# Last unit and tail of a two-layer graph network: final norm of the last but one group moved forward and shared with ScalarE

## What was changed

In the last unit (k = 31) VectorE centres, scales and shifts three of the four samples of group 14 (two before), and GpSimd applies the affine of the fourth (before, of two, in the closing step). The contexts of that unit start one projection earlier. In the closing step VectorE makes group 14's residuals and final statistics before the layer norm of group 15. ScalarE makes the four applies of group 14's final norm and two of group 15's, by a scale and a bias (`fshift`) that VectorE computes; all six were VectorE's. Group 15 is written to `x_res` in place of `y_out`, and its two halves leave after VectorE's two and ScalarE's two applies.

```diff
+
+        def out_buf(g):
+            return x_res if g == NG - 1 else y_out
+
+        def on_dve(g):
+
+            return 2 * (g + 1) + (g >= NG - 2)
+
+        def norms(n):
+
+            return 2 * n - (n > NU - 2)
+
+        def on_pool(g):
+            return G * (g + 1) - on_dve(g)
...
                 if g is not None:
-                    sp.wait_ge(dve_out, 4 * (g + 1))
+                    if g == NG - 2:
+                        sp.wait_ge(act_out, 4)
+                    else:
+                        sp.wait_ge(dve_out, 4 * (g + 1))
                     sp.dma_start(out_g[g], y_out[:, :, :]).then_inc(d_out, 16)
-            for q in (0, 2):
-                sp.wait_ge(dve_out, 4 * (NG - 1) + q + 2)
-                sp.dma_start(out_g[NG - 1][:, q:q + 2, :], y_out[:, q:q + 2, :]).then_inc(d_out, 16)
+
+            z = out_buf(NG - 1)
+            sp.wait_ge(dve_out, 4 * (NG - 2) + 2)
+            sp.dma_start(out_g[NG - 1][:, 0:2, :], z[:, 0:2, :]).then_inc(d_out, 16)
+            sp.wait_ge(act_out, 6)
+            sp.dma_start(out_g[NG - 1][:, 2:4, :], z[:, 2:4, :]).then_inc(d_out, 16)
...
                     projection(1)
-                    projection(2)
-                    for q in range(KC):
+                    for q in range(G):
                         context(q)
-                        projection(3 + q)
-                    context(3)
+                        projection(2 + q)
...
                 def normalize(q):
-                    if q == 2:
+                    if q == 2 or k == NU - 1:
                         need(act, dve_shift, k)
                     nc.scalar.activation(c_sb[pb][:, q, 0:H], c_sb[pb][:, q, 0:H], ACT.Identity,
                                          bias=shift[:, q:q + 1], scale=gain[:, q:q + 1])\
                         .then_inc(act_norm, 1)
+
+                def final_apply(q, g):
+
+                    need(act, dve_fshift, g - (NG - 2) + 1)
+                    if g == NG - 2 and q == 0:
+                        act.wait_ge(d_out, 16 * (NG - 1))
+                    nc.scalar.activation(out_buf(g)[:, q, :], c_sb[unit_of(g, 1) % 2][:, q, 0:H], ACT.Identity,
+                                         bias=fshift[:, q:q + 1], scale=rstd[:, q:q + 1]).then_inc(act_out, 1)
...
                         n_high(0)
+                    else:
+                        v_high(2)
                     e_high(1)
                     if this:
                         n_high(1)
-                        n_high(2)
+                        for q in range(G):
+                            c_copy(q)
+                            n_high(2 + q)
+                        normalize(3)
+                        v_high(1)
                     else:
-                        v_high(2)
                         v_high(3)
-                    for q in range(G):
-                        c_copy(q)
-                        if this and q < KC:
-                            n_high(3 + q)
-                    if this:
-                        v_high(1)
-                    normalize(2)
-                    normalize(3)
+                        for q in range(G):
+                            c_copy(q)
+                        normalize(2)
+                        normalize(3)
+                        for q in range(G):
+                            final_apply(q, NG - 2)
+                        for q in (2, 3):
+                            final_apply(q, NG - 1)
...
                     need(dve, dve_den2, k)
-                    need(dve, act_norm, 2 * (k - 1))
+                    need(dve, act_norm, norms(k - 1))
...
                     c = c_sb[unit_of(g, 1) % 2][:, q, 0:H]
-                    need(dve, dve_za, 2 * g + q + 1)
+                    need(dve, dve_za, on_dve(g - 1) + q + 1)
...
                         need(dve, d_x[g % 2], x_loads(g + 2))
-                    if q < 2:
-                        need(dve, dve_z, 2 * g + q + 1)
+                    mine = on_dve(g) - on_dve(g - 1)
+                    if q < mine:
+                        need(dve, dve_z, on_dve(g - 1) + q + 1)
                     else:
-                        need(dve, pool_z, 2 * g + q - 1)
+                        need(dve, pool_z, on_pool(g - 1) + q - mine + 1)
...
                 def final_apply(q, g):
-                    if q == 0:
+                    if q == 0 and g < NG - 2:
                         need(dve, pool_rstd, g + 1)
                         need(dve, d_out, 16 * (g + 1))
-                    nc.vector.tensor_scalar(y_out[:, q, :], c_sb[unit_of(g, 1) % 2][:, q, 0:H],
+                    nc.vector.tensor_scalar(out_buf(g)[:, q, :], c_sb[unit_of(g, 1) % 2][:, q, 0:H],
                                             fmv[:, q, 0:1], rstd[:, q:q + 1], ALU.subtract, ALU.mult)\
                         .then_inc(dve_out, 1)
+
+                def final_shift(g):
+                    need(dve, pool_rstd, g + 1)
+                    need(dve, act_out, 4 * (g - NG + 2))
+                    nc.vector.scalar_tensor_tensor(fshift[:, :], fmv[:, :, 0], -1.0, rstd[:, :],
+                                                   ALU.mult, ALU.mult).then_inc(dve_fshift, 1)
...
                     dve.wait_ge(d_bias[1], 16)
-                if not after:
+                if k == NU - 1:
                     masked(0)
-                    if this:
-                        v_bias(0)
+                    v_bias(0)
                     masked(1)
-                    if this:
-                        for o in range(3):
-                            n_low(o)
-                        for q in range(KC):
-                            stats(q)
-                            n_low(3 + q)
-                        stats(3)
-                        aggregate()
-                        v_bias(1)
-                        centre(0)
-                        centre(1)
-                        layernorm_scalars()
-                    else:
-                        v_bias(2)
-                        v_bias(3)
-                        affine(0, final)
-                        affine(1, final)
-                        residual(0, final)
-                        residual(1, final)
-                        for q in range(G):
-                            stats(q)
-                        aggregate()
-                        centre(0)
-                        centre(1)
-                        layernorm_scalars()
-                        affine(0, normed)
-                        affine(1, normed)
-                        residual(2, final)
-                        residual(3, final)
-                        final_scalars(final)
-                        residual(0, normed)
-                        residual(1, normed)
-                        for q in range(G):
-                            final_apply(q, final)
-                        residual(2, normed)
-                        residual(3, normed)
-                        final_scalars(normed)
-                        for q in range(G):
-                            final_apply(q, normed)
+                    n_low(0)
+                    n_low(1)
+                    for q in range(KC):
+                        stats(q)
+                        n_low(2 + q)
+                    stats(3)
+                    aggregate()
+                    for q in range(KC):
+                        centre(q)
+                    n_low(5)
+                    layernorm_scalars()
+                    v_bias(1)
+                    for q in range(KC):
+                        affine(q, normed)
+                    return
+                if k == NU:
+                    masked(0)
+                    masked(1)
+                    v_bias(2)
+                    residual(0, final)
+                    residual(1, final)
+                    v_bias(3)
+                    residual(2, final)
+                    residual(3, final)
+                    final_scalars(final)
+                    for q in range(G):
+                        stats(q)
+                    aggregate()
+                    centre(0)
+                    centre(1)
+                    layernorm_scalars()
+                    affine(0, normed)
+                    affine(1, normed)
+                    final_shift(final)
+                    for q in range(G):
+                        residual(q, normed)
+                    final_scalars(normed)
+                    final_shift(normed)
+                    for q in range(2):
+                        final_apply(q, normed)
...
                     need(pool, dve_fvar, g + 1)
+                    if g == NG - 1:
+                        pool.wait_ge(act_out, 4)
...
                     n = unit_of(g, 1)
-                    need(pool, act_norm, 2 * n + q - 1)
+                    nth = q - G + on_pool(g) - on_pool(g - 1) + 1
+                    need(pool, act_norm, norms(n) + nth)
                     if g == 0 and q == 2:
                         pool.wait_ge(d_small, 16 * 4)
```

(39 more changed lines are left out.)

## The computation

```python
for l in range(L):                                    # L = 2
    m_left = einsum('bsh,oh->bso', h, W_left[l]); m_right = einsum('bsh,oh->bso', h, W_right[l])
    u_left = einsum('bih,bjh->bij', h, m_left) / sqrt(H); u_right = einsum('bih,bjh->bij', h, m_right) / sqrt(H)
    u = u_left * adj_tri + u_left * diag_mask + u_right * swapaxes(adj_tri, 1, 2)
    delta_exp_u = exp(u) * adj
    attention = delta_exp_u / (sum(delta_exp_u, axis=2, keepdims=True) + 1e-10)
    h_lin = einsum('bsh,oh->bso', h, W_lin[l]) + b_lin[l]
    z = matmul(attention, h_lin)
    h = relu((z - mean(z)) / (std(z, ddof=1) + 1e-3) * ln_a[l] + ln_b[l])
out = layernorm(x + h)                                # eps 1e-5, no affine
```

## Baseline

| | before |
|---|---|
| time, median of 3 runs | 876.26 us (876.06 to 876.56) |
| profiled execution: time / span | 875.26 us / 873.4 us |
| busy: TensorE / VectorE / ScalarE / GpSimd | 97% / 75% / 47% / 45% of the span |
| 845.9 to 874 us: TensorE / VectorE / ScalarE / GpSimd busy | 2.49 / 22.64 / 4.11 / 14.68 us |
| 845.9 to 874 us: granted TensorE clock | 0.60 |

### Its profile

One profiled execution on the slowest core, in us unless ns is written; L12 is line 12 of the kernel. 1 busy time (PEld: TensorE's weight loads), 2 busy tenths in 40 slices (PEclk: granted clock), 3 DMA queues, 4 the chain that ended last, 5 costly groups with the idle time before them and its releaser, 6 DMA issues.

```text
span 873.4 us, 13318 instructions
## 1 busy us (share of the span) xinstructions
PE 845.4 (97%) x4660; PEld 755.8 (87%) x4660; DVE 656.0 (75%) x1405; ACT 411.9 (47%) x764; POOL 392.4 (45%) x409
## 2 busy tenths in 40 slices
PE   8999999999999999999999999999999999999980
PEld 7998889898898998889898898998889898899870
DVE  5675776778867687776778867687776778857677
ACT  5554544445544445544445544445544455543540
POOL 2432453633536444453633536444453633536244
PEclk9999999999999999999999999999999999999995
DMA  8801013031220403013031220403013030210101
GB/s 242 198 13 37 14 48 85 13 110 25 66 56 13 121 13 110 14 48 85 14 109 25 67 55 13 121 13 110 14 48 85 13 109 13 69 53 2 37 0 72
DMA packets 94945, 51.31 MB, mean 59 GB/s; under 512 B 67232, under 2 KB 94752, under 8 KB 94880
## 3 DMA queue, kind: packets, MB, share of 16 engines
q1 hardware_dynamic: 94880, 50.48, 21.6%
HBM read 37.88 MB, written 12.58 MB: 58 GB/s over the span
## 4 chain that ended last, share of the span: by engine, by line
PE 84%; DVE 9%; ACT 4%; issue 2%; POOL 0%; POOLq 0%; DVEq 0%
PE ps_n L326 13%; PE ps_n L328 13%; PE ps_n L327 13%; PE ps_v L326 7%; PE ps_v L328 7%; PE ps_v L327 7%; PE ps_u L326 5%; PE ps_u L328 5%; PE ps_u L327 5%; PE ps_c L326 3%; PE ps_c L328 2%; PE ps_c L327 2%; DVE c_sb L780 2%; PE ps_t L431 2%; DVE shift L766 2%
## 5 line engine op out<-in xcount | busy, mean ns | idle before, releaser
L1031 POOL TENSOR_TENSOR v_lo<-vb,v_hi 128x384 fp32r<-128x384 f32 x128 | 128.9, 1008 | 152.4 <-ACT v_hi L548 152.3
L560 ACT ACTIVATE n_hi<-ps_n 128x512 fp32r<-128x512 f32 x192 | 114.5, 596 | 171.3 <-PE ps_n L328 171.1
L740 DVE TENSOR_TENSOR n_lo<-ps_n,n_hi 128x512 fp32r<-128x512 f32 x192 | 131.9, 687 | 84.0 <-ACT n_hi L560 82.4
L1042 POOL TENSOR_TENSOR std<-mv,half 128x4 f32<-128x4 f32 x32 | 39.2, 1224 | 203.1 <-DVE mv L755 203.1
L326 PE MATMUL ps_v<-wlinT_hi,hT_hi 128*128 128x384 f32 x384 | 129.1, 336 | 0.3 <-DVE vb L734 0.2
L328 PE MATMUL ps_v<-wlinT_hi,hT_lo 128*128 128x384 f32 x384 | 128.8, 335 | 0.0
L327 PE MATMUL ps_v<-wlinT_lo,hT_hi 128*128 128x384 f32 x384 | 128.6, 335 | 0.0
L734 DVE TENSOR_TENSOR vb<-ps_v,b_bc 128x384 f32<-128x384 f32 x128 | 71.0, 555 | 76.1 <-PE ps_v L328 61.0
L326 PE MATMUL ps_n<-hT_hi,wL_hi 128*128 128x512 f32 x288 | 116.5, 404 | 0.3 <-DVE wL_lo L696 0.3
L548 ACT ACTIVATE v_hi<-vb 128x384 fp32r<-128x384 f32 x128 | 66.3, 519 | 103.2 <-DVE vb L734 101.9
L326 PE MATMUL ps_n<-hT_hi,wR_hi 128*128 128x512 f32 x288 | 113.8, 395 | 0.0
(11 more groups left out here) (116 smaller groups left out, 1745.8 us busy)
## 6 DMA issues: line engine op xcount, KB each, us to landing
x_in<-in_x_dram SPq DMA_DIRECT2D x60, 192.0 KB, 3.8
out_dram<-y_out SPq DMA_DIRECT2D x15, 768.0 KB, 3.6
x_res<-in_x_dram SPq DMA_DIRECT2D x14, 768.0 KB, 4.4
adjT<-in_adj_dram SPq DMA_DIRECT2D x64, 64.0 KB, 2.3
adj_in<-in_adj_dram SPq DMA_DIRECT2D x16, 256.0 KB, 2.8
x_in<-in_x_dram SPq DMA_DIRECT2D x3, 768.0 KB, 4.4
c_sb<-in_L_gnn_W_left_dram SPq DMA_DIRECT2D x2, 576.0 KB, 6.8
y_out<-in_L_gnn_W_right_dram SPq DMA_DIRECT2D x2, 576.0 KB, 8.5
```

The source lines that it names most:

```text
L560: nc.scalar.activation(n_hi[:, ch, :, side, :], ps_n[o % 2][:, :].rearrange("p (q i) -> p q i", q=G), ACT.Copy).then_inc(act_nhi, 1)
L740: nc.vector.tensor_tensor(n_lo[:, ch, :, side, :], ps_n[o % 2][:, :].rearrange("p (q i) -> p q i", q=G), n_hi[:, ch, :, side, :].bitcast(F32),
L1031: nc.gpsimd.tensor_tensor(v_lo[n % 2][:, q, 0:H], vb[:, q % 2, :], v_hi[n % 2][:, q, 0:H].bitcast(F32), ALU.subtract)\
L1042: nc.gpsimd.tensor_tensor(std[:, :], mv[:, :, 1], half[:, :], ALU.pow)\
```

## On the chip

Change in run time: -0.5%.

The changed kernel takes 871.52 us (median of 5, 870.98 to 871.88) against 876.06 us of the kernel before in the same session (875.62 to 876.56): the ratio is 0.995, with a 95% interval of 0.9939 to 0.9961, so 4.5 us less. The profiled execution took 870.98 us and its span is 869.3 us.

What follows compares the result with a forecast made beforehand. The prediction took VectorE to bound the kernel's end. Work leaving its list (-4.8 us), cheaper last applies (-0.3) and added cost (+1.1) summed to about -4.0 us, giving 872.3 us, range 870.7 to 873.9 us.

Steps and rivals of the forecast that it cites:

- the residuals, moved ahead of the stats: VectorE, before group 15's context is ready: residuals and scalars run where it had waited or made two affines.
- The four applies: VectorE, after group 15's stats: group 14's four final applies leave that stretch, 2.18 us.
- The other part: VectorE, after group 15's stats: two group 14 residuals with statistics, 2.1 us, and aggregation and variance, about 0.5 us, leave.
- The added cost: Last unit and closing step: small shifts, late scores, GpSimd's extra affine and a later v_bias(3), together 0.6 to 1.2 us.
- the last n_low: Last unit: it stands behind three centre passes of about 0.55 us each, so scores start some 0.4 us late.
- GpSimd's fourth affine: GpSimd: two passes of 0.92 us delay the softmax's multiply by about as much.
- The two shifts: VectorE: two small shifts are added, about 0.3 us together.
- ScalarE's half of the last applies: End of kernel: VectorE keeps half, 0.8 us; ScalarE's two take 1.31 us against 1.65 us for four, 0.3 us won.
- what leaves the list: VectorE, after group 15's stats: two residuals with statistics, aggregation and variance, and four applies of group 14 leave, 4.8 us.
- The slower end that was named: Before the stats: residuals at 1.22 us beside GpSimd delay group 15's norm some 5 us, giving 877 us; slower's chance 0.02.

## Afterwards

### Why the prediction was right, and where its sizes were off

The forecast was 872.3 us, 4.0 us less than before; the kernel took 871.52 us, 4.5 us less than before in the same session.

**Main cause.** VectorE's own list set the end, and the change took work out of that list behind the layer norm of the last group. From the end of that group's stats, the statistics that its layer norm starts with, to the end of the last variance, that of its final norm, VectorE needed 13.95 us before (853.49 to 867.44 us) and 9.52 us after (853.85 to 863.37 us). With the four applies of the last but one group put back on VectorE alone, the kernel took 873.63 us and this stretch 11.20 us (1.68 us more); with that group's last two residuals and its statistics put back alone, 873.25 us and 12.27 us (2.75 us more). The two add up to the 4.43 us that the change took out. Of VectorE's timeline before the change, the two passes ahead of the stats that are spoken of below and the last variance:

```profile
...
845.84 0.56 DVE L734 TENSOR_TENSOR vb<-ps_v,b_bc 128x384 f32<-128x384 f32 x1 [1.01 <-PE ps_v L328]
846.31 2.32 DVE L786 SCALAR_TENSOR_TENSOR c_sb<-c_sb,gain,b_bc 128x384 f32<-128x384 f32 x2
...
867.27 0.17 DVE L810 TENSOR_SCALAR fvar<-fmv 128x4 f32<-128x4 f32 x1
...
```

**What makes that work cheap where it went.** The forecast said that the residuals, moved ahead of the stats, run where VectorE had waited or had made affines that the last unit now takes. That is so, and it is a condition, not a detail. With the closing step changed and the last unit left as before, the kernel took 876.10 us, no clear difference from before (876.37 us): the stretch behind the stats was short (9.76 us), but the stats ended 4.03 us later, since the other two residuals and the statistics now stood ahead of them, behind the two affines as before, and waited for GpSimd's affines. With the last unit changed as well, the stats end only 0.17 us later than before. The last unit changed alone was worth 1.5 us (874.86 us).

**The four applies, forecast at 2.18 us.** They were worth 1.68 us in the trace (1.8 us measured). Putting them back removes the small wait for GpSimd's affine (0.16 us) and some slowing of residuals beside it. The other part, two residuals with statistics and the scalars, forecast at 2.6 us behind the stats, was 2.75 us there; as the stats could end 1.79 us earlier without that work, its net worth was 0.95 us by the traces, 1.4 us by the times.

**The added cost, forecast as 0.6 to 1.2 us and entered as 1.1 us.** This is the term that was mis-sized: 0.17 us of it reached the end of the stats. The delay itself was there. TensorE waited 0.52 us for the last n_low behind the three centre passes (0.4 forecast), v_bias(2) of the closing step (the bias pass of the third sample) started 0.86 us later, and the fourth copy of the context, the last that the stats need, ended 0.83 us later, counted from the first v_bias of unit 31. GpSimd's fourth affine had a small part in it: the softmax's multiply was ready to start at 843.77 us, when its exp ended, and started at 844.01 us, where the forecast had about the 0.92 us of a pass. ScalarE's fourth copy, before and after:

```profile
...
850.26 0.49 ACT L553 ACTIVATE c_sb<-ps_t 128x386 f32<-128x386 f32 x1 [0.65 <-PE ps_t L328]
...
```

```profile
...
851.28 0.49 ACT L574 ACTIVATE c_sb<-ps_t 128x386 f32<-128x386 f32 x1 [0.36 <-PE ps_t L351]
...
```

What the forecast left out is that this path had time to spare: before, VectorE came to the stats at 851.57 us, 0.82 us after that copy had ended (850.75 us). The later context fell into that gap. VectorE's own list did not become longer there: from v_bias(2) to the end of the stats it took 9.22 us before and 8.53 us after. It no longer waits 1.01 us for the last values matmul, since two residuals run there, and the two affines, 2.25 us from the start of the first to the next instruction, are gone. The two shifts cost about the 0.3 us forecast: the first took 0.95 us, but the residual behind it took 0.55 us in place of 1.35 us before, and the second takes 0.2 us up to the applies.

**ScalarE's half of the last applies, forecast as 0.3 us won.** From the last variance to the end of the span it was 5.96 us before and 5.93 us after. Two applies of ScalarE take 1.31 us against 1.65 us for VectorE's four, but a shift of 0.2 us now stands ahead of them: they end 2.64 us after the last variance, against 2.79 us before, and of these 0.15 us the end of the span shows 0.03 us.

The sum by the traces is -4.43 + 0.17 - 0.03 = -4.29 us; the time fell by 4.54 us, and both lie within the interval of the ratio (3.4 to 5.3 us). That the forecast came so near is in part luck: what leaves the list (4.8 us forecast, 4.43 us measured) and the last applies (0.3 and 0.03 us) were put 0.64 us too high together, and the added cost (1.1 and 0.17 us) 0.93 us too high, so that the errors nearly cancel.

**The slower end that was named**, residuals beside GpSimd at 1.22 us and the last context behind them, came true in one of its links: one residual ahead of the stats took 1.20 us. It cost its 0.65 us on VectorE and no more: the fourth copy of the context ended at 851.77 us, before VectorE's own list came to the stats at 851.92 us, so nothing waited for the context.

### What to carry to other kernels

When one engine's list sets the end, ask of each instruction behind the last dependence whether it needs that dependence; what does not can go to an engine that is idle there, or ahead of it. Moving work ahead pays only as far as the engine really idles there, and idle time may first have to be made by moving that time's own work a stage earlier: here the last unit alone was worth 1.5 us, the closing step alone nothing clear of the noise (0.3 us), and both together 4.5 us. A delay that is put on another path costs only what is left of it when the engine that sets the end comes to need it. Check at the end how near the next list is; here VectorE already waits 0.16 us for GpSimd, so less work on VectorE alone would win little more there.

### What the runs showed of the hardware that was not expected

The first fshift, an instruction of four columns, took 0.95 us, and the same instruction later took 0.16 us. It started at 857.01 us, just after GpSimd's 128x384 multiply (856.85 us), and ended at 857.96 us; the multiply ended at 857.94 us. With the four applies put back that fshift is gone, and the next VectorE instruction, a residual, took 1.35 us in place of 0.55 us. The trace before the change had this already: the residual in that place took 1.35 us (856.65 to 858.00 us), and in the last unit another instruction of four columns took 0.85 us. VectorE and GpSimd there:

```profile
...
839.99 0.85 DVE L760 SCALAR_TENSOR_TENSOR den<-std,den 128x4 f32<-128x4 f32 x1
...
```

```profile
...
839.66 1.16 POOL L1031 TENSOR_TENSOR v_lo<-vb,v_hi 128x384 fp32r<-128x384 f32 x1
...
```

They end at 840.84 and 840.82 us. In the changed kernel GpSimd has nothing beside that instruction, and it took 0.14 us:

```profile
...
839.00 0.14 DVE L794 SCALAR_TENSOR_TENSOR den<-std,den 128x4 f32<-128x4 f32 x1
...
```

So in this kernel a VectorE instruction with two tiles as inputs that starts just behind the start of a large GpSimd pass is not done before that pass ends, however small it is. The Trainium skill, page "SBUF — State Buffer", section "Who interferes with whom", says that the second input of such a VectorE instruction comes through a read interface shared with GpSimd, that the shared ports are an exclusive lock, and that the order of issue decides who blocks; the ends at 857.96 and 857.94 us agree. No run was made to take GpSimd's pass away, so this rests on the traces, and on 0.85 against 0.14 us above all.

The four stats, with one tile as input, do not show this: in the kernel before they took 1.92 us (851.57 to 853.49 us) while GpSimd ran affine passes, as much as the 1.93 us of the changed kernel, where GpSimd ran only a power of 128x4 beside them. But one tile as input is not enough to be spared: the second of group 14's four applies in the kernel before, which has one, took 1.02 us (862.90 to 863.92 us) where a GpSimd pass ran from 862.81 to 863.71 us, and the three others took 0.47 us each. Nor does every pair with two tiles behave so: the two centre passes of group 15 took 1.18 us together beside GpSimd's power of 128x4, about twice the 0.54 to 0.56 us of one unhindered pass of that size.
